# PSUM banks from a table with an entry per place, and new orders for all five engines

**Profiler page.** The page is one execution under the profiler, slowest core; times in us unless marked ns, Lnnn a source line. Parts: engine busy times, 40 slices in busy tenths (PEclk is TensorE's granted clock), DMA queues, the critical chain, the costliest instruction groups (busy, mean ns, idle before and its releaser), DMA issues.

```text
span 2571.9 us, 43694 instructions
## 1 busy us (share of the span) xinstructions
PE 2387.7 (93%) x15754; PEld 1011.3 (39%) x15754; DVE 1953.7 (76%) x3983; ACT 1787.1 (69%) x3603; POOL 1077.2 (42%) x1342
## 2 busy tenths in 40 slices
PE   6999999999877999999999999999999999999877
PEld 3445454454412233333333333333333333333345
DVE  5767868678677778887887888888887888878434
ACT  4767667677145677877777777777877777777743
POOL 2545646456332333444443344434444444332322
PEclk9999999999769899999999999999999999999988
DMA  2000000000311121222222122212222222220000
GB/s 77 1 1 1 1 1 1 5 24 1 98 41 44 52 59 49 65 58 55 76 61 64 48 69 57 56 45 67 57 65 58 58 76 61 55 62 23 22 25 13
DMA packets 108560, 112.91 MB, mean 44 GB/s; under 512 B 15809, under 2 KB 96951, under 8 KB 107319
## 3 DMA queue, kind: packets, MB, share of 16 engines
q1 hardware_dynamic: 108345, 110.12, 15.7%
HBM read 14.80 MB, written 1.05 MB: 6 GB/s over the span
## 4 chain that ended last, share of the span: by engine, by line
PE 59%; DVE 20%; POOL 8%; ACT 4%; DMA 3%; issue 3%; SPq 2%; POOLq 0%; DVEq 0%; ACTq 0%
DVE A L1584 9%; PE psum L1110 7%; PE psum L1093 6%; PE psum L1081 5%; PE psum L1016 5%; PE psum L982 5%; PE psum L991 4%; PE psum L1203 4%; PE psum L1210 4%; DVE A L1606 3%; DMA A<-A 3%; PE psum L906 3%; PE psum L958 2%; PE psum L1175 2%; POOL A L1977 2%
## 5 line engine op out<-in xcount | busy, mean ns | idle before, releaser
L1584 DVE TENSOR_REDUCE A<-psum 128x1 f32<-128x512 f32 x1536 | 994.0, 683 | 211.0 <-PE psum L1093 206.5
L1801 ACT ACTIVATE A<-psum 128x512 f32<-128x512 f32 x1536 | 820.0, 600 | 274.3 <-PE psum L1081 140.1
L1093 PE MATMUL psum<-A 64*128 64x512 bf16 x1536 | 489.6, 396 | 47.5 <-DVE A L1584 35.2
L1081 PE MATMUL psum<-A 64*128 64x512 bf16 x1536 | 418.8, 388 | 19.6 <-ACT A L1801 12.6
L1110 PE MATMUL psum<-A 128*9 128x512 f32 (+1 forms) x3072 | 408.5, 610 | 1.0 <-ACT A L1810 0.2
L1946 POOL TENSOR_TENSOR A<-A,rden 128x512 f32<-128x512 f32 x256 | 264.4, 1057 | 212.7 <-DVE rden L1469 212.7
L1093 PEld LDWEIGHTS psum<-A 64*128 64x128 bf16 x1536 | 124.8, 96 | 376.8 <-DVE A L1584 332.4
L1831 ACT ACTIVATE A<-psum 77x512 f32<-77x512 f32 x384 | 203.9, 594 | 38.4 <-PE psum L1165 36.3
L1977 POOL TENSOR_TENSOR A<-A 128x512 f32<-128x512 f32 (+1 forms) x78 | 96.7, 1239 | 305.6 <-DMA A<-A 305.5
L1081 PEld LDWEIGHTS psum<-A 64*128 64x128 bf16 x1536 | 106.0, 94 | 251.8 <-issue 103.0
L1742 ACT ACTIVATE A<-psum,nm 128x512 f32<-128x512 f32 x256 | 175.5, 686 | 42.0 <-DVE nm L1457 38.5
(11 more groups left out here) (210 smaller groups left out, 3824.2 us busy)
## 6 DMA issues: line engine op xcount, KB each, us to landing
A<-A SPq DMA_DIRECT2D x456, 128.0 KB, 2.4
A<-A SPq DMA_DIRECT2D x336, 64.0 KB, 2.0
A<-zero SPq DMA_DIRECT2D x51, 128.0 KB, 2.3
wl<-in_wl SPq DMA_DIRECT2D x6, 1024.0 KB, 5.2
A<-A SPq DMA_DIRECT2D x36, 78.0 KB, 2.1
A<-in_nT SPq DMA_DIRECT2D x1, 1664.0 KB, 6.7
A<-in_w SPq DMA_DIRECT2D x2, 512.0 KB, 7.3
A<-in_w SPq DMA_DIRECT2D x1, 1024.0 KB, 6.7
```

Of the source, the lines that this page charges most:

```text
L1081: handle.matmul(bank(b), k_st[bt][lo:lo + ROW, h // 2, k * P:(k + 1) * P], q_st[m % 3][lo:lo + ROW, h // 2, :], start=True, stop=True).the ...
L1093: handle.matmul(bank(b), q_st[m % 3][lo:lo + ROW, pair, q * P:(q + 1) * P], k_st[bt][lo:lo + ROW, pair, :], start=True, stop=True).then_in ...
L1584: handle.tensor_reduce(nm[:, pair // 4, q, j, pair % 4:pair % 4 + 1], bank(3 + j), AX.X, ALU.max, negate=True).then_inc(mx, 1)
L1801: handle.activation(pT[:, block % 2, i % GROUP, :], bank(ring_of["scores", m, i]), ACT.Exp, scale=HD1 ** -0.5).then_inc(ex, 1)
```

**Starting point.**

| what | value |
|---|---|
| median of three runs | 2564.12 us (2562.75 to 2568.66) |
| the profiled execution, its span | 2574.09 us, 2571.9 us |
| PE, DVE, ACT, POOL busy | 2387.7 (93%), 1953.7 (76%), 1787.1 (69%), 1077.2 us (42%) |
| score maxima: matmul L1093, 1536 of them | 489.6 us busy, 396 ns each |
| their reductions: DVE L1584, 1536 of them | 994.0 us busy, 683 ns each; DVE idle 206.5 us before them for PE L1093 |
| exponentials: ACT L1801, 1536 of them | 820.0 us busy, 600 ns each |

**Task.**

```python
h = x + cross0(x, ctx);  h = h + bitnet_ffn(h)       # first layer, per batch entry
for l in range(6):                                   # 24 steps: layer x batch entry
    h = h + self_attention(adaln(h)) ; h = h + cross_attention(adaln(h), ctx)
    h = h + f2 @ gelu(f1 @ adaln(h) + f1_b) + f2_b
out = x + h + experts_top1(x + h)
```

**Change tried.** Every matmul group and its consumer look up the bank by the name and the number of the part in a table: `BANKS0` and `LAST_FFN_BANKS` for the first layer, `BANKS` for a layered step, `EXPERTS_BANKS` for the experts. Any of the eight banks can serve any part. The helper functions that gave banks by rule and the ring are gone. The order tables of the first layer (`TENSOR0`, `SCALAR0`, `VECTOR0`, `POOL0`) and of a step (`TENSOR`, `SCALAR`, `VECTOR`, `POOL`, `SYNC`) have new places, and so have the guests: the last batch entry's first feed-forward net, and the experts, nearly all of which are now in `"last"`. The matmuls and the operations of the other engines are the same.

```diff
-        ring_of = {}
-        for name, i, m in parts(TENSOR, STEPS):
-            if name in ("scores", "cross_scores"):
-                ring_of[name, m, i] = len(ring_of) % 3
...
+        BANKS = {
+            "scores": [2, 0, 7, 2, 5, 7, 2, 1, 0, 1, 4, 1, 2, 1, 3, 2, 7, 4, 1, 0, 6, 1, 3, 0, 2, 1, 3, 0, 6, 4, 3, 0, 7, 4, 6, 0, 1,
...
+            "maximum": [3, 1, 6, 0, 1, 3, 6, 2, 3, 0, 2, 3, 7, 4, 0, 3, 4, 0, 7, 3, 2, 1, 0, 6, 7, 2, 6, 4, 3, 0, 7, 3, 4, 7, 1, 3,
...
+            "weigh": [5, 5],
+            "cross_weigh": [6, 1],
+            "cross_max": [[6, 7], [3, 4], [6, 7], [2, 3], [3, 4], [3, 4], [6, 7], [3, 4]],
+        }
...
+        def one(name):
+
+            return BANKS[name][0]
+
+        def ffn_bank(name, i, bt):
+
+            return (LAST_FFN_BANKS if bt == B - 1 else BANKS0)[name][i]
+
+        def two(pair):
+
+            lo, hi = pair
+            return psum[:, lo:hi + 1:hi - lo, :]
...
                 if name == "maximum":
                     pair, q, j = i // 8, i % 8 // 2, 1 - i % 2
-                    b, lo = 3 + j, ROW * j
+                    b, lo = BANKS["maximum"][i], ROW * j
...
                 if name == "scores":
                     g, k, h = i // 16, i % 16 // GROUP, GROUP * (i // 16) + i % GROUP
-                    b, lo = ring_of[name, m, i], ROW * (h % 2)
+                    b, lo = BANKS["scores"][i], ROW * (h % 2)
...
         EXPERTS_TENSOR = {
-            ("cross_max", 0, 22): [("e_turn", 0, 0)],
-            ("f1", 0, 21): [("e_logits", 0, 0)],
-            ("f1", 2, 21): [("e_up", 0, 0)],
...
+            ("catt_turn", 0, 23): [("e_turn", 0, 0)],
+            ("f2", 0, 23): [("e_turn", 0, 1), ("e_logits", 0, 0)],
+            "last": [("e_up", 0, 0), ("e_up", 1, 0), ("e_up", 2, 0), ("e_up", 3, 0), ("e_turn2", 0, 0), ("e_turn2", 1, 0),
...
```

More of the change, by code:

```diff
@@ L283, in build @@
         DONE_ROWS = STEPS - B + 3
[L285 to L311, removed]
         def x1(m):
@@ L363, in build @@
[L363 to L368, removed]
@@ new lines, in build @@
+            "project_c": [-3, 12, 36, 59, 97, 114, 145, 173],
+            "ctx_turn": [40, 47, 64, 67, 98, 99, 120, 121, 140, 141, 160, 174, 191, 196, 222, 223],
+            "project_q": [-16, 16, 41, 49, 93, 116, 139, 171],
+            "out": [234, 235, 236, 237],
+            "project_k": [-2, 30, 50, 53, 96, 115, 146, 172],
+            "b_turn": 274,
+            "b_up": [277, 278, 282, 292],
+            "b_turn2": [339, 340],
+            "b_down": 343,
+            "z_turn": -52,
+            "project_v": [-41, -40, -39, -20, -19, -18, -6, -5, -4, -1],
@@ L398, in build @@
+            "ctx_turned": [48, 52, 67, 69, 95, 96, 112, 116, 128, 129, 142, 154, 164, 169, 188, 189],
+            "q_out": [8, 31, 47, 53, 90, 113, 126, 151],
+            "c_out": [18, 26, 40, 62, 94, 114, 132, 152],
+            "k_out": [19, 37, 54, 58, 92, 109, 135, 153],
+            "b_scale": 216,
+            "b_turned": 227,
+            "b_relu": [229, 230, 237, 243],
+            "b_square": 245,
+            "b_scale2": 259,
+            "b_turned2": [279, 280],
         }
         VECTOR0 = {
-            "ctx_kv": -131,
@@ L401, in build @@
[L401 to L407, removed]
@@ new lines, in build @@
+            "maximum": [-118, -116, -114, -108, -100, -97, -94, -90, -85, -84, -79, -76, -72, -70, -65, -61, -57, -55, -52, -46, -38,
+                -35, -32, -30, -24, -20, -17, -16, -6, -5, 2, 5],
+            "ctx_stats": -259,
+            "ctx_kv": -127,
+            "lat_norm": -256,
+            "turned": [-106, -105, -99, -98, -91, -86, -81, -78, -77, -73, -68, -67, -63, -56, -54, -50, -48, -45, -40, -36, -29,
+                -22, -21, -18, -10, -4, -3, -1, 7, 18, 19, 20],
+            "x_norm": 271,
@@ L419, in build @@
+            "ctx_max": [-119, -101, -88, -74, -59, -39, -26, -7],
+            "x_stats": 153,
+            "x_out": 28,
+            "b_stats": 29,
+            "b_norm": 35,
+            "b_square": 39,
+            "b_quant": 48,
+            "b_affine": 67,
+            "b_square2": 69,
+            "b_max": 82,
+            "b_levels": 87,
+            "b_round": 88,
             "b_clip": 89,
             "b_out": 94,
-            "lat_norm": -165,
-            "lat_stats2": -161,
-            "lat_norm2": -159,
@@ L424, in build @@
[L424 to L427, removed]
+            "lat_stats2": -164,
+            "lat_norm2": -158,
+            "lat_kv": -154,
+            "lat_stats": -276,
             "ctx_norm": -140,
-            "ctx_stats": -265,
         }
@@ L446, in build @@
[L446 to L450, removed]
@@ L462, in build @@
[L462 to L471, removed]
+            "so": 788,
+            "cross_scores": [982, 983, 984, 986, 987, 989, 990, 992, 994, 997, 998, 1012, 1013, 1016, 1017, 1032],
+            "maximum": [427, 429, 434, 436, 437, 442, 445, 446, 448, 450, 453, 456, 458, 460, 462, 463, 472, 473, 476, 479, 481, 483,
+                489, 493, 494, 498, 499, 502, 503, 504, 507, 509, 510, 515, 517, 521, 522, 529, 533, 534, 540, 541, 545, 546, 550,
+                551, 555, 560, 570, 573, 574, 576, 582, 583, 585, 586, 594, 597, 599, 602, 608, 610, 614, 617],
@@ new lines, in build @@
+            "co_turn": [1021, 1045],
+            "c_turn": 825,
+            "shift_turn": [524, 632],
+            "cq": 832,
+            "ck": 636,
+            "cv": 637,
+            "catt_turn": 1052,
+            "co": 1058,
+            "o_turn": [677, 762],
+            "cross_max": [884, 912, 924, 925, 931, 938, 947, 956],
+            "f_turn": 1087,
+            "f1": [1099, 1102, 1103, 1104],
+            "f2": 1110,
+            "s_turn": 364,
+            "qk": [369, 380],
+            "cshift_turn": 966,
@@ L490, in build @@
+            "f_mod": 488,
+            "gelu": 493,
+            "shift_out": [212, 269],
+            "o_out": [278, 314],
+            "s_mod": 135,
+            "cshift_out": 426,
+            "v_out": 143,
+            "att_out": 334,
+            "cross_exp": [433, 434, 435, 436, 437, 438, 439, 440, 441, 442, 443, 452, 453, 454, 455, 461],
+            "co_out": [451, 464],
+            "c_mod": 362,
+            "cv_out": 272,
+            "catt_out": 471,
         }
         VECTOR = {
-                        "max": [-77, -75, -74, -73, -72, -69, -68, -67, -66, -65, -64, -62, -61, -60, -59, -57, -55, -54, -52, -51, -50, -48, -47,
@@ L501, in build @@
+            "x_so": 91,
+            "c_stats": 96,
+            "cdivide": [193, 206],
+            "cq_rope": [107, 111],
+            "ck_rope": [18, 19],
+            "x_co": 213,
             "f_stats": 214,
-            "divide": [37, 76],
-            "cross_max": [131, 136, 152, 155, 157, 160, 163, 168],
+            "divide": [40, 78],
+            "cross_max": [132, 145, 151, 152, 155, 159, 164, 167],
             "x_f": 237,
-            "s_stats": -114,
-            "qk_rope": [-99, -97, -95, -92],
+            "s_stats": -120,
@@ L519, in build @@
+            "c_thirds": 49,
+            "ck_thirds": 39,
+            "f_norm": 62,
+            "f_bias": 63,
+            "s_norm": 21,
         }
         SYNC = {
-            "layer": -56,
-            "q_zero": -55,
-            "q_swap": -54,
-            "cshift_rows": -11,
-            "k_swap": -52,
-            "q_rows": -51,
-            "k_rows": -50,
-            "ck_swap": -35,
-            "shift_rows": [-44, -34],
-            "c_swap": -19,
-            "c_zero": -18,
-            "c_rows": -17,
@@ L533, in build @@
-            "ck_rows": -29,
+            "q_swap": -98,
+            "cshift_rows": -55,
+            "k_swap": -96,
+            "q_rows": -95,
+            "k_rows": -94,
+            "shift_rows": [-86, -79],
+            "c_swap": -64,
+            "q_zero": -105,
+            "c_zero": -62,
+            "layer": -103,
+            "ck_swap": -74,
+            "c_rows": -59,
+            "ck_rows": -71,
         }
         EXPERTS_TENSOR = {
-            ("cross_max", 0, 22): [("e_turn", 0, 0)],
@@ new lines, in build @@
+            ("cdivide", 1, 23): [("e_norm", 0, 0)],
+            ("x_co", 0, 23): [("e_stats", 0, 1)],
+            ("x_f", 0, 23): [("e_norm", 0, 1), ("e_stats", 0, 2), ("e_norm", 0, 2)],
+            "last": [("e_top", 0, 0), ("e_pick", 0, 0), ("e_mul", 0, 0), ("e_mul", 1, 0), ("e_mul", 2, 0), ("e_mul", 3, 0), ("e_top",
+                0, 1), ("e_pick", 0, 1), ("e_mul", 0, 1), ("e_mul", 1, 1), ("e_sum", 0, 0), ("e_mul", 2, 1), ("e_mul", 3, 1),
+                ("e_sum", 0, 1), ("e_top", 0, 2), ("e_pick", 0, 2), ("e_mul", 0, 2), ("e_stats", 0, 3), ("e_mul", 1, 2), ("e_mul", 2,
+                2), ("e_mul", 3, 2), ("e_norm", 0, 3), ("e_top", 0, 3), ("e_pick", 0, 3), ("e_mul", 0, 3), ("e_sum", 0, 2), ("e_mul",
+                1, 3), ("e_mul", 2, 3), ("e_mul", 3, 3), ("e_sum", 0, 3)],
@@ L616, in build @@
-            ("maximum", 12, 1): [("b_down", 0)],
```

(194 more changed lines are left out.)

526 lines of the change are left out of this document (231 added, 295 removed), and 10 rows, old and new, of the table EXPERTS_POOL.

**Forecast.** The prediction took hand-off of banks between a nearly always busy TensorE and VectorE as the bound. From 2564 us it took 75 for the steps, nothing for the first layer, and added 30 for the tail: 2519 us, range 2445 to 2582.

**Effect.** The kernel now needs 5.7% less time.

The kernel takes 2423.59 us (2419.82 to 2425.34, four runs) against 2563.52 us for the kernel before on the same chip: a ratio of 0.9432 (95% interval 0.9407 to 0.9456), or 140 us faster. The prediction was 2519 us with a range from 2445 to 2582.

The account below looks back on a forecast made before the run.

Parts of the forecast that it names:

- The table lets TensorE run ahead, the new orders decide whether it does: Layered steps: the table lets TensorE run several banks ahead of each consumer; whether it does depends on the new orders.
- The term of the steps: Layered steps, 690 to 2380 us: 75 us saved, taken between about 70 and about 280 us, allowing slack for chains.
- TensorE's recorded gaps: Layered steps: filling only TensorE's gaps, busy 383 of each 400 us, would save about 70 us over 1690 us.
- a busy TensorE is not at its peak: Layered steps: TensorE busy 383.22 of 400 us need not be at peak; a lone 0.39 us matmul fills its pipeline time too.
- VectorE full: Layered steps: going on past TensorE's gaps until VectorE has no idle time left would save about 280 us.
- First layer: I take nothing: First layer: TensorE is busy nearly throughout, so no gain was counted there.
- The price of the tail: Tail: all four expert batches stand behind the last step; net 30 us more, after the drain gives some back.
- the end behind the last step's addition: After step 23's last residual addition: two more expert batches cost some 36 us, as much as the two already there.
- the drain before it: Drain from 2380 us: it loses the expert filler but follows its latency, giving back perhaps 6 us.
- The rival that steps keep their length with the tail paid in full: Whole kernel: steps stay bound by their long chain, tail costs 36 us, 2600 us; chance of slower overall 0.27.

**Why the prediction fell short.**

The forecast was 2519 us with a range from 2445 to 2582, and 2423.6 us were measured.

- **Main cause, not foreseen as it is.** The layered steps got shorter because new orders and free banks came together; neither does it alone. A step took 70.2 us before. With the old orders and free banks it took 69.8 us, under two ways of choosing them; with the new orders and only three banks for maxima and four for scores, 70.2 us; with both, 67.6 us by a plain choice of banks and 66.0 us with the change's table. In whole times these are 2531.7 and 2525.3, 2507.5, 2442.7 and 2423.6 us, against 2563.5 to 2572.7 for the kernel before. VectorE's idle time for a maximum to come, in 900 us of the steps (1200 to 2100 us), goes the same way: 97.6 us before, 95.9 and 93.2 with the old orders and free banks, 84.5 with the new orders and few, 70.0 and 69.2 with both. The new lists weren't run with exactly the old bank rule, and which of the five engines' lists matters wasn't separated.
- **"The table lets TensorE run ahead, the new orders decide whether it does": right in kind.** From a third to three quarters of the maxima, 640 of them, the trace of before shows never more than two started and not yet reduced; after, 298 of the 640 start as the third or fourth; with the banks freed under the old orders, 121 as the third and none as the fourth. Running ahead is not enough by itself: with the new orders and few banks 243 start as the third, at the old pace. The wait for a reduction tells still less. In the 900 us the maxima's weight loads waited 157.8 us for one before, 48.1 with the old orders and free banks, 57.9 after; but with shared banks other groups' loads wait for the same reductions, and over all groups it is 157.8, 107.2 and 156.1 us, which does not follow the pace. That the old list brings each group about when the old rule had allowed it fits the counts of maxima; it wasn't shown directly, and what holds the old list stays open.
- **The term of the steps was mis-sized: 75 us predicted, 124.9 us measured from the first to the last maximum.** The step that failed was to scale by TensorE's recorded gaps (17 of 400 us, 70 us in all) and to add next to nothing. The text had itself said that a busy TensorE is not at its peak, and then used the gaps. In 1000 us from 1200, the windows give 955.15 us busy before and 967.38 after; per step of 70.2 and 66.0 us that is 67.1 and 63.8 us busy, 3.1 and 2.2 us idle. Of 4.2 us gained per step, 3.2 came out of "busy". With the old orders and free banks, 933.70 of the 1000 us were busy: more gaps than before, at nearly the same pace. The Trainium skill (Trainium Kernel Development and Optimization, Performance Expectations) calls matmul busy time a bad measure of how close a kernel is to its roofline, because matmuls are pipelined, and names the busy share of the weight loads among the good ones. By that rule, the trace agrees: the matmuls' share went from 93 to 94%, that of the loads from 39 to 42%, while the time fell by 5.7%. The other limit that the prediction named, VectorE full, would have allowed 280 us; VectorE went from 83 to 86% in those 1000 us.
- **"First layer: I take nothing": wrong.** The first maximum came at 662.4 instead of 690.0 us, 27.6 us earlier, although TensorE was busy 651.02 of 690 us: the same reading of "busy", which fell to 626.51 us. With the first layer's old lists and banks it came at 687.4 to 690.0 us, with its new ones at 660.0 to 663.1, whatever banks the later steps had. How orders and banks of the first layer share this wasn't separated. The first three steps, in which the pipeline fills and the last feed-forward net of the first layer is a guest, gave 31.4 of the 124.9 us; freeing banks alone gave 19.6 us there (212.7 to 193.1), the new orders with few banks 29.6 us. The mean granted clock of these three steps rose as well, from 0.79 to 0.83 (0.82 with banks freed alone), so a part of this may be the clock.
- **The price of the tail, 30 us: right for the old kernel, too high in the change.** With the old kernel and all experts last, the time rose from 2572.7 to 2599.4 us, 27 us; the end behind the last step's addition grew by 34.0 us (36 predicted) and the drain before it gave nothing back (6 predicted). In the change that end grew by only 18.7 us, as the first expert sum comes 17.1 us after the addition instead of 32.5. The drain shrank by 14.9 us, so that the tail as a whole cost 4 us. The drain was shorter in every run with freer banks in the steps: 143.2 and 140.0 us with the old orders and the guests in place, 135.2 to 139.9 us with the new orders, instead of 154.8; losing the guests alone left it at 154.
- The error is thus on one side: 50 us in the steps, 28 in the first layer, 26 in the tail, less the 10 us by which the profiled run of before was slow. The rival that steps keep their length with the tail paid in full, 2600 us, did not occur; but with either half of the change alone the steps did keep their length (69.8 and 70.2 us).

**What to carry to other kernels.**

A buffer pool and the order of the lists are one resource: lists that ran with two banks for their maxima kept that pace when they were given seven, and lists that run ahead fell back when the banks were few, so change both and then measure. Don't size a possible gain on TensorE by the gaps between busy stretches: here three quarters of a step's gain came out of "busy". Count how many of the consumers' operations pass in a fixed window, and add a wait up over all groups before you say that it fell, as with shared banks it may only have changed its name. Price moved work by its own run, and then look at where it went: two expert batches more behind the last step cost 34.0 us there in the old kernel and 18.7 us in the new one.

**What the runs showed of the hardware.**

A wait for a bank need not show as a gap between matmuls: before, the maxima's weight loads stood idle 332.4 us for reductions and the matmuls themselves 35.2 us, and the same 15754 matmuls were "busy" 2387.7 us in one order and 2272.0 us in another, at a granted clock of 1.00 in the steps of both. And with filler in the drain the clock was higher: with the experts as guests the drain of 155 us ran at a mean of 0.88, without them at 0.69 (old kernel, 154 us) and 0.71 (after, 140 us). Yet without guests it was no longer in the old kernel. TensorE's matmuls make up most of the chain that ended last in both, 92.7 of the 155 us with guests and 95.7 of the 154 us without, so the drain's length isn't set by the other engines alone; whether the guests' room and the lower clock cancelled wasn't separated.
